# Top-2 mixture: gate rows on four groups of 32 rows, one bias product, and VectorE's choice steps spread between the gated products

## The diff under test

The gates lie in another order: before, 64 transposed gate rows were ordered as (scaled or plain, high or low part, half, expert) and copied as 64 rows and again 32 rows; after, they are ordered as (half, scaled or plain, high or low, expert), so that one half has 32 rows, and all 64 are copied twice, to rows 0 to 63 and 64 to 127. The broadcast of an even unit reads rows 0 to 31 and 32 to 63 for its two halves, that of an odd unit rows 64 to 95 and 96 to 127. The bias is one product of 128 rows in place of two of 32 rows. In TensorE's order the turning of the gates and the bias product come before the two broadcasts. VectorE does one step of the choice after each gated product instead of up to four in a row. The gates come from the second maximum: with the first lowered to 0, the gates are 1/(1+exp(m2)) and exp(m2)/(1+exp(m2)), so the Exp of all 8 logits, the product with it and the sum over them go; ScalarE computes exp(m2) and adds 1, and GpSimd multiplies the second choice by exp(m2). The diff, with most of the preparation of constants left out:

```diff
@@ -1356,9 +1355,10 @@
 def mixture_constants(m, g):
 
     g.rx, g.unit, g.rev = m.sb("rx", [P, TW]), m.sb("unit", [P, P]), m.sb("rev", [P, E1])
-    g.bb, g.bias = m.sb("bb", [ROWS, 2, C]), m.sb("bias", [ROWS, 2, 2 * C], F32R)
-    g.r16, g.hmask = m.sb("r16", [ROWS, G2]), m.sb("hmask", [ROWS, 2])
-    g.sel, g.zero = m.sb("sel", [ROWS, G2, C], F32R), m.sb("zero", [P, 1])
+    g.bb, g.bias = m.sb("bb", [P, 2, C]), m.sb("bias", [P, 2, C], F32R)
+    g.folded_unit, g.r8 = m.sb("folded_unit", [P, GROUP]), m.sb("r8", [P, E1])
+    g.plain4, g.hmask = m.sb("plain4", [P, GROUPS32]), m.sb("hmask", [P, 2])
+    g.sel, g.zero = m.sb("sel", [P, E1, C], F32R), m.sb("zero", [P, 1])
     g.x2 = [[m.sb(f"x2_{u}{i}", [P, N]) for i in range(2)] for u in range(2)]
     g.x2_in = [[m.sem(f"x2i{u}{i}") for i in range(2)] for u in range(2)]
     g.mix_blank, g.mix_folded, g.mix_chain = (m.sem(n) for n in ("mix_blank", "mix_folded", "mix_chain"))
...
+        dve.tensor_copy(g.sel[:], bcast(g.r8[:], 2, C))
...
+        dve.tensor_tensor(g.bb[:], bcast(g.bn[:], 1, 2), bcast(g.hmask[:], 2, C), ALU.mult
+                          ).then_inc(g.mix_chain, 1)
...
+        dve.tensor_copy(g.bias[:], g.bb[:]).then_inc(g.mix_chain, 1)
...
+        dve.tensor_tensor(g.bias[C:P], g.bb[C:P], g.bias[C:P].bitcast(F32), ALU.subtract)
...
@@ -1437,7 +1444,7 @@
     UNITS = 2 * EP
     PAIRS = CHUNKS // 2
     NEVER = -1.0e30
-    LINKS, POOL_LINKS = 9, 4
+    LINKS, POOL_LINKS = 8, 5
     ND_SEM = 4 * 16
     with ExitStack() as ctx:
         m = Mem(nc, ctx, "tm")
@@ -1449,11 +1456,11 @@
 
         V, LV = (m.sb(n, [P, GR]) for n in ("V", "LV"))
         R = [m.sb(f"R{u}", [P, GR]) for u in range(2)]
-        L0, L, EX, A_, F1, F2 = (m.sb(n, [P, GR, E1]) for n in ("L0", "L", "EX", "A", "F1", "F2"))
-        m1, total = m.sb("m1", [P, GR]), m.sb("total", [P, GR])
-        GG = m.sb("GG", [P, 2, 2 * TILES, G2])
-
-        gp = [m.sb(f"gp{u}", [P, 2 * TILES, 2, 2, G2], F32R) for u in range(2)]
+        L0, L, A_, F1, F2 = (m.sb(n, [P, GR, E1]) for n in ("L0", "L", "A", "F1", "F2"))
+        m1, m2, e2, total = (m.sb(n, [P, GR]) for n in ("m1", "m2", "e2", "total"))
+        GG = m.sb("GG", [P, 2, GR, E1])
+
+        gp = [m.sb(f"gp{u}", [P, GR, 2, 2, E1], F32R) for u in range(2)]
         gT = [m.sb(f"gT{i}", [P, N], F32R) for i in range(2)]
         bankA, bankB = m.ps("bankA"), m.ps("bankB")
         po = [m.ps(f"po{i}") for i in range(2)]
@@ -1462,7 +1469,7 @@
         y_st = m.sems("yst", 2)
         s = {n: m.sem(n) for n in (
             "x3", "tiledA", "tiledB", "readA", "readB", "lnv", "rstd", "logits",
-            "logits_used", "scaled", "shifted", "lowered", "exp", "chosen", "weighed", "inverse", "gates",
+            "logits_used", "scaled", "shifted", "lowered", "exp", "plus_one", "chosen", "inverse", "gates",
             "turned", "gcopied", "bcast", "z", "zmm", "y")}
         chain, pool_chain, act_chain = (m.sem(n) for n in ("chain", "pchain", "achain"))
         Xv = g.X[:].rearrange("p (s n) -> p s n", s=2)
@@ -1551,8 +1558,9 @@
                     wait(pe, s["gcopied"], 2 * t + i)
                     wait(pe, s["readB"], min(read, CHUNKS))
                     for v in range(TILES):
+                        r = 2 * (i * TILES + v)
                         last = pe.transpose(bankB[0:C, v * P:v * P + P],
-                                            gp[t % 2][:, i * TILES + v].rearrange("p a l e -> p (a l e)").bitcast(F32),
+                                            gp[t % 2][:, r:r + 2].rearrange("p h a l e -> p (h a l e)").bitcast(F32),
                                             unit[:])
                     last.then_inc(s["turned"], 1)
 
@@ -1562,15 +1570,17 @@
                         wait(pe, s["gcopied"], 2 * t + i + 1)
                     wait(pe, s["z"], t * UNITS + q - 1)
                     for h in range(2):
-                        at, rows = h * E1 + 2 * ep, slice(h * C, h * C + 2 * G2)
-                        last = pe.matmul(pg[q % 2][:, h * N:h * N + N], sel[rows, at:at + 2].rearrange("p e c -> p (e c)"),
+                        at = q % 2 * C + h * GROUP
+                        rows = slice(at, at + GROUP)
+                        last = pe.matmul(pg[q % 2][:, h * N:h * N + N],
+                                         sel[rows, 2 * ep:2 * ep + 2].rearrange("p e c -> p (e c)"),
                                          gT[i][rows], start=True, stop=True)
                     last.then_inc(s["bcast"], 1)
 
-                def biases(t, i, part):
-                    if part == 0:
-                        wait(pe, s["y"], 2 * t + i - 1)
-                    pe.matmul(po[i][:], bias[PLAIN, part], gT[i][PLAIN], start=(part == 0), stop=False,
+                def biases(t, i):
+                    wait(pe, s["gcopied"], 2 * t + i + 1)
+                    wait(pe, s["y"], 2 * t + i - 1)
+                    pe.matmul(po[i][:], bias[:].rearrange("p h c -> p (h c)"), gT[i][:], start=True, stop=False,
                               skip_group_check=True)
 
                 def experts(t, q):
@@ -1586,17 +1596,17 @@
                     for p in range(EP):
                         if now(t):
                             tiles(t, p // 2, p % 2)
+                        if now(ex) and p == 0:
+                            turn_gates(ex, 1, 2 * t)
+                        if now(near) and p == 2:
+                            turn_gates(near, 0, 2 * t + 1)
+                        if now(ex) and p % 2 == 0:
+                            biases(ex, p // 2)
                         for q in (2 * p + 2, 2 * p + 3):
-                            if now(ex) and p % 2 == 0:
-                                biases(ex, p // 2, q % 2)
                             if q < UNITS and now(ex):
                                 broadcast(ex, q)
                             if q >= UNITS and now(near):
                                 broadcast(near, q - UNITS)
-                        if now(ex) and p == 0:
-                            turn_gates(ex, 1, 2 * t)
-                        if now(near) and p == 2:
-                            turn_gates(near, 0, 2 * t + 1)
                         if now(ex):
                             experts(ex, 2 * p)
                             experts(ex, 2 * p + 1)
@@ -1637,15 +1647,22 @@
                     wait(act, s["turned"], n + 1)
                     wait(act, s["zmm"], (n - 1) * EP)
                     act.activation(gT[i][0:C], bankB[0:C, :], ACT.Copy)
-                    act.activation(gT[i][C:C + 2 * G2], bankB[0:2 * G2, :], ACT.Copy).then_inc(s["gcopied"], 1)
+                    act.activation(gT[i][C:P], bankB[0:C, :], ACT.Copy).then_inc(s["gcopied"], 1)
+
+                def exp_second(t):
+
+                    wait(act, chain, t * LINKS + 6)
+                    wait(act, s["gates"], t)
+                    act.activation(e2[:], m2[:], ACT.Exp).then_inc(s["exp"], 1)
+                    act.wait_ge(s["exp"], t + 1)
+                    act.activation(total[:], e2[:], ACT.Identity, bias=1.0).then_inc(s["plus_one"], 1)
 
                 for t in range(STEPS):
                     near, ex = t - 2, t - 3
+                    if now(near):
+                        exp_second(near)
                     if now(ex):
                         copy_gates(ex, 1)
-                    if now(t - 1):
-                        wait(act, s["shifted"], t)
-                        act.activation(EX[:], L[:], ACT.Exp).then_inc(s["exp"], 1)
                     if now(t):
                         read_tiles(t, 0)
                     if now(near):
@@ -1664,31 +1681,31 @@
                 def scale(t):
                     wait(pool, s["rstd"], t + 1)
                     wait(pool, s["logits"], 4 * t + 4)
+                    wait(pool, chain, (t - 1) * LINKS + 7)
                     pool.tensor_tensor(L[:], L0[:], over(R[t % 2][:]), ALU.mult).then_inc(s["logits_used"], 1)
                     pool.wait_ge(s["logits_used"], t + 1)
                     pool.tensor_tensor(L[:], L[:], rbias[:].unsqueeze(1).to_broadcast(wide), ALU.add
                                        ).then_inc(s["scaled"], 1)
 
-                def lower(t, links, done):
+                def lower(t, links, top, done):
 
                     pool.wait_ge(chain, t * LINKS + links)
-                    pool.tensor_tensor(L[:], L[:], over(m1[:]), ALU.subtract).then_inc(s[done], 1)
-
-                def weigh(t):
-                    link = Chain(pool, pool_chain, base=t * POOL_LINKS)
+                    pool.tensor_tensor(L[:], L[:], over(top[:]), ALU.subtract).then_inc(s[done], 1)
+
+                def weigh_second(t):
+                    wait(pool, s["exp"], t + 1)
                     wait(pool, s["chosen"], t + 1)
-                    link(pool.tensor_tensor(F1[:], F1[:], F2[:], ALU.add))
-                    wait(pool, s["exp"], t + 1)
```

(94 more changed lines are left out.)

## What the kernel has to compute

```python
def _L1_ffn_ref(x, router_w, router_b, expert_w, expert_b):
    B, N, D, C, E, K = (8, 4096, 64, 64, 8, 2)
    router_probs = jax.nn.softmax(x @ router_w + router_b, axis=-1)
    top_p, top_i = jax.lax.top_k(router_probs, K)
    top_p = top_p / jnp.sum(top_p, axis=-1, keepdims=True)
    expert_out = jnp.einsum('bnd,edc->bnec', x, expert_w) + expert_b
    gathered = jnp.take_along_axis(expert_out, top_i[..., None], axis=2)
    return jnp.einsum('bnk,bnkc->bnc', top_p, gathered)
...
    x = x + _L1_conv_ref(_ln_c(x), L1_conv_w_ud, L1_conv_w_du, L1_conv_w_lr, L1_conv_w_rl)
    t = _to_tokens(x)
    t = t + _L1_ffn_ref(_ln_t(t), L1_ffn_router_w, L1_ffn_router_b, L1_ffn_expert_w, L1_ffn_expert_b)
    x = _from_tokens(t, x)
```

## Where the time went without the edit

| what | value |
|---|---|
| median of 3 | 2099.27 us (2098.44 to 2100.49) |
| span of the profiled execution | 2093.4 us |
| TensorE matmul, VectorE, ScalarE, GpSimd busy over the span | 95%, 58%, 50%, 29% |
| mixture | from about 1655 us to the end |
| its expert products L1580 | x1024, 249.2 us |
| its gated products L1726 | x256, 301.7 us, 1211 ns each |
| its gate broadcasts L1566 | x512, 100.7 us |
| reciprocals (L1781, one a step) from 1800 to 2000 us | x15, so a step takes about 13.3 us |

### Its profile

One profiled execution on the slowest core, in us unless ns is written; L12 is line 12 of the kernel. 1 busy time (PEld: TensorE's weight loads), 2 busy tenths in 40 slices (PEclk: granted clock), 3 DMA queues, 4 the chain that ended last, 5 costly groups with the idle time before them and its releaser, 6 DMA issues. The chain is left out here.

```text
span 2093.4 us, 42016 instructions
## 1 busy us (share of the span) xinstructions
PE 1989.3 (95%) x14940; PEld 1531.5 (73%) x14940; DVE 1205.2 (58%) x2549; ACT 1036.3 (50%) x2879; POOL 611.9 (29%) x698
## 2 busy tenths in 40 slices
PE   6999993799999989999999999999999799999998
PEld 3555551477777779999999999999999544444443
DVE  5888879566666653222222222232222499999998
ACT  4888874444444413333344444444444455555552
POOL 5888864433222200000000000000000455555551
PEclk9999996699999999999999999999999799999999
DMA  4955540323222200000000000000000366666663
GB/s 114 257 180 177 176 151 16 96 81 99 83 101 90 94 22 1 0 0 0 0 3 0 0 0 0 21 0 0 0 0 0 91 155 158 158 162 158 156 151 87
DMA packets 192679, 159.14 MB, mean 76 GB/s; under 512 B 25848, under 2 KB 159000, under 8 KB 192536
## 3 DMA queue, kind: packets, MB, share of 16 engines
q1 hardware_dynamic: 190840, 156.89, 26.9%
q0 software_dynamic: 512, 0.53, 0.1%
q10 hardware_dynamic: 1184, 0.00, 0.0%
HBM read 56.70 MB, written 67.11 MB: 59 GB/s over the span
## 5 line engine op out<-in xcount | busy, mean ns | idle before, releaser
L1247 PE MATMUL s_ps<-g_ring,g_T 128*128 128x128 f32 x7620 | 852.5, 274 | 7.9 <-DVE g_ring L1294 7.9
L1247 PEld LDWEIGHTS s_ps<-g_ring,g_T 128*128 128x128 f32 x7620 | 851.4, 191 | 8.7 <-DVE g_ring L1294 8.5
L1283 DVE SCALAR_TENSOR_TENSOR g_ring<-s_ps,s_xs 128x128 f32<-128x128 f32 x508 | 148.7, 293 | 416.7 <-PE s_ps L1247 416.7
L1346 ACT ACTIVATE g_X<-g_ring 128x256 f32<-128x256 f32 x254 | 172.1, 678 | 294.4 <-DVE g_ring L1283 294.4
L1726 DVE TENSOR_TENSOR tm_Z<-tm_pg,tm_nd 128x1024 f32<-128x1024 f32 x256 | 301.7, 1211 | 7.3 <-PE tm_pg L1566 6.3
L1580 PE MATMUL tm_po<-tm_Z,g_wexp 128*64 128x512 f32 x1024 | 249.2, 608 | 0.0
L1330 ACT ACTIVATE g_X<-g_ring 64x256 f32 x256 | 106.9, 417 | 203.4 <-DVE g_ring L1283 201.2
L1283 DVE SCALAR_TENSOR_TENSOR g_ring<-s_ps,g_X 128x128 f32<-128x128 f32 x254 | 74.2, 292 | 209.2 <-PE s_ps L1247 209.2
L1662 POOL TENSOR_TENSOR g_X<-g_x,g_X 128x512 f32<-128x512 f32 x64 | 83.0, 1298 | 349.7 <-POOLq L1223 286.0
L1369 POOL MEMSET g_zero<- 128x1 f32 x1 | 0.1, 98 | 574.2 <-POOLq L1223 574.2
L1341 ACT ACTIVATE s_xs<-g_X 128x256 f32<-128x256 f32 x254 | 161.3, 637 | 0.6 <-PEq L1223 0.6
(11 more groups left out here) (282 smaller groups left out, 3037.6 us busy)
## 6 DMA issues: line engine op xcount, KB each, us to landing
tm_nd<-g_X SPq DMA_DIRECT2D x256, 128.0 KB, 2.4
g_X<-in_x SPq DMA_DIRECT2D x128, 128.0 KB, 2.9
x1s<-g_X SPq DMA_DIRECT2D x64, 256.0 KB, 2.1
x1tok<-g_X SPq DMA_DIRECT2D x64, 256.0 KB, 2.4
g_x<-x2s SPq DMA_DIRECT2D x64, 256.0 KB, 3.0
y<-tm_yo SPq DMA_DIRECT2D x128, 128.0 KB, 2.5
g_X<-x1s SPq DMA_DIRECT2D x32, 256.0 KB, 2.8
x2s<-g_X SPq DMA_DIRECT2D x32, 256.0 KB, 2.0
```

What stands on the lines that cost most here:

```text
L1247: last = pe.matmul(out, g.T[i][:, d * P:d * P + P], g.ring[(u - 1) % RING][:, images(c), d:d + 64], start=(d == 0), stop=(d == ND - 1))
L1283: dve.scalar_tensor_tensor(g.ring[n % RING][:, images(c), inner], conv, 0.0, x[:, images(c)], ALU.max, ALU.add).then_inc(y_ready[c], 1)
L1346: act.activation(line(*place(n)), g.ring[n % RING][:, :, inner], ACT.Copy).then_inc(stored, 1)
```

## A guess before measuring

TensorE, never idle, was taken to bound the mixture: broadcasts -0.8 us and bias product +0.4 gave -0.4 a step, -13 us over 32 steps; with VectorE's closer hand-over 2086 us, range 2073 to 2098.

## On the chip

About level: a run takes 0.18% less time than it did.

Over 20 runs of each the kernel after took 2094.06 us (2090.76 to 2097.55), the kernel before 2097.70 us. The ratio is 0.9982 (95% interval 0.9976 to 0.9988): faster by 0.18%, 3.6 us, where 2086 was forecast from 2099.27, 13 us. The two profiled executions differ the other way (spans 2095.7 and 2093.4 us), because the blocks ahead of the mixture, in which nothing but the making of small constants changed, took 6.25 us longer in the profiled execution of the kernel after: its first token tile starts at 1643.31 us against 1637.06.

What follows compares the result with a forecast made beforehand.

Steps and rivals of the forecast that it cites:

- from TensorE's sum to the length of a step: Mixture steps: TensorE's net -0.4 us makes a step 12.9 us; 32 steps give -13 us.
- TensorE sets the pace: Mixture, 32 steps of some 13.3 us: TensorE, busy 100.00 of 100 us, never idle; VectorE busy 97.07.
- the wait for the PSUM tile: Rival: broadcasts don't overlap, each waiting for a gated product; 0.4 us more a step, about 2110 us; slower by over 0.2%: 0.07.
- Four broadcasts side by side: TensorE's gate broadcasts on four row groups: 0.45 us instead of 0.66, four times a step, -0.8 us.
- The single bias product: TensorE: one product over 128 rows takes 0.3 us, two small ones about 0.13 together; twice +0.2, +0.4 us a step.
- VectorE down by about a microsecond: VectorE in a step: gate sum goes (0.32 us), most of ten choice steps fall from 0.32 to 0.16; below TensorE.
- Later gates cost nothing: Mixture: gates come about 2.5 us later than before, read as still ahead of their transposes.
- The constants cost nothing: Ahead of the mixture: constants are made in the last scan's gaps and cost nothing.

## Review

### Why the prediction missed

The forecast was 2086 us, a gain of 13, from a steady step 0.4 us shorter. The gain was 3.6 us, 0.18%, and the steady step became 0.1 us longer (13.35 to 13.44 us).

**Main cause.** The step that failed is the one from TensorE's sum to the length of a step: with net 0.4 us less on TensorE the step was to be 12.9 us, and VectorE, brought below TensorE, was to follow. TensorE's own work did fall, to 12.74 us. But the steady step after the change is not a sum of TensorE's work; it is a loop of both engines. The second two of the four gate broadcasts may start only when the second of two gated products has ended, and VectorE can make these products only when the broadcasts are there. TensorE's shorter work is lost in that wait. The parts of the loop, read from the trace, add up to 6.72 us, and twice that is 13.44. In the rounds with a bias product the four broadcasts took 0.43 us where 0.45 was forecast; in the other rounds they took 0.78 us, more than the 0.66 before, with a weight load that waited for the gated product. With the bias product left out, 0.41 us twice a step, the step fell only from 13.44 to 13.05 us, with VectorE busy 99.3% of the time. A TensorE-bound step would have fallen to 12.6. And where a variant took the choice step (0.20 us) out from between the two gated products without holding VectorE up elsewhere, that short round became 0.19 us shorter.

**TensorE sets the pace.** Only half true before. Its rounds had hardly a wait, but VectorE was just as full: its steps ran one into the other, and the 3% that its busy share left free were mostly the gaps between choice steps that feed each other. In the kernel before, a second pair of broadcasts already started right behind the gated product that it needs (VectorE's product ends at 1854.09 us):

```profile
1854.15 0.49 PE L1566 MATMUL tm_pg<-tm_gT,g_sel 32*128 32x512 f32 x2
```

and that round lasted 3.69 us where its twin lasted 3.61. With GpSimd's first subtraction moved ahead in the kernel before, one choice step took 0.52 us longer, TensorE's work stayed, and the step grew by 0.51 us. VectorE waited for TensorE at one gated product a step, 0.12 us by its start, so a saving on TensorE alone was worth an estimated 0.1 us there. The forecast named the wait for the PSUM tile only as the way to a slower kernel.

**Four broadcasts side by side, 0.2 us less, four times a step.** Right as a saving on TensorE (0.23 us in a long round, and 0.23 in a short one if nothing waited), but the step got little of it. With the four groups alone undone the step was 13.65 us, so they are worth 0.21 us a step, not 0.8. The Trainium skill, "TensorE: Matmul & The Clock Gate", section "The mechanism", says that a weight load overlaps running matmuls only where its row group differs. This trace agrees: the four weight loads took 0.19 us together with four groups and 0.30 with two, and with two the broadcasts took 0.66 us in all instead of 0.43.

**The single bias product, 0.3 us each, 0.2 more than before.** Under-sized: it took 0.41 us (start to start), twice 0.11 us more. The two small products beside the broadcasts had cost 0.13 and 0.04 us; the forecast took the 0.13 for both rounds, and it came from the round in which the broadcasts waited for VectorE. Transposes that no longer stand directly before the expert products took 0.38 us instead of 0.55, which the forecast left unchanged. Round by round: the rounds with a bias product went from 3.69 and 3.61 to 3.58 us, the others from 3.02 to 3.14, in sum +0.1.

**VectorE down by about a microsecond.** Over-sized. Taking its waits out (7.2 us in 15 steps, 0.48 each), VectorE's own work is at most 13.44 - 0.48 = 12.96 us, 0.4 less than before. Counted with the 0.08 us by which VectorE's steps overlap when none of them waits, it is an estimated 12.5 against 13.2. The forecast took 0.16 us, the distance from the reciprocal to the gated product behind it, for what a choice step costs when spread out; a choice step costs 0.20 so. And one choice step falls beside GpSimd's two token additions and takes 0.67 us on average instead of 0.29. That alone doesn't set the step: it falls in one half of the step, and both halves last 6.72 us. In the variant with two choice steps at other places, two of them took 1.19 and 0.83 us and the step grew to 14.39 us. The Trainium skill, "SBUF — State Buffer", section "Who interferes with whom", says that a VectorE instruction with two SBUF inputs contends with a GpSimd one that reads SBUF, and that issue order decides which of them is blocked. The traces agree: it is the choice steps with two SBUF inputs that stretch, and each ends 0.14 to 0.15 us after the GpSimd operation that ran when it started, while the one-input maxima (0.29 us beside the same addition) and the gated products, which read PSUM, keep their times. Spreading still paid a little: with the steps back behind the odd units it was 13.55 us.

**Later gates cost nothing.** Right in the steady steps: no transpose waited for them. In the filling the first transposes waited 2.3 us for GpSimd's gates, which they didn't before; the filling was shorter all the same.

**The constants cost nothing.** Nothing speaks against it: in seven kernels with the new constants the mixture began at 1635.9 to 1643.3 us, in the two with the old ones at 1637.1 and 1640.8.

**What gained the 3.6 us.** Filling and emptying, which the forecast left out. In the traces the filling is 5.0 us shorter and the last step with the emptying 1.3, against 2.4 lost in the steady steps. While the pipeline filled before the change, ScalarE's exponential of all logits waited up to 4.3 us for GpSimd's subtraction, and TensorE's tiles 5.0 us behind it; after it the longest such wait is 1.5 us. Parts of this were tried alone. The exponential put back made the first gated product 1.4 us later and the filling 1.3 us longer, but the kernel not measurably slower (0.9983 of before, give or take 0.0011); the subtraction put ahead in the kernel before made the first product 1.9 us sooner, but the filling no shorter (82.6 us to 82.2). TensorE's clock mixes in: in the kernel before it was granted at 0.50 (1.2 GHz) from 1645.7 to 1669.5 us, after idle gaps, up to 32 us after the first tile; in the one after at 0.50 for 10 us in two pieces, and at 1.00 (2.4 GHz) from 23 us after the first tile on. 3.0 of the 5.0 us lie in the one step that spans this. With the broadcasts on two groups the same step took 15.8 us although the first gated product came as early. How the gain divides between fewer waits and clock stays open.

### What to carry to other kernels

Where two engines are both over 95% busy and pass double-buffered tiles to each other, write the loop (who releases whom, how long to there) before adding up what one of them saves; the saving ends where the partner's chain begins. Before spreading small VectorE steps, look at what GpSimd does at each new moment: in these traces a step with two SBUF inputs cost its own time only where no GpSimd operation was under way when it started, or one about to end. A busy share of 97% doesn't mean 3% to spare: the rest can be gaps between steps that depend on each other. A pipeline of 32 steps has a filling and an emptying whose waits and low clock are worth as much as 0.2 us a step.

### What the runs showed of the hardware that was not expected

- A VectorE step of 128 x 128 with two SBUF inputs took 0.28 us alone and up to 1.19 us on average beside GpSimd's additions of 128 x 512 (1.3 us each). Wherever such a step took over 0.45 us in the mixture, in any of the nine kernels, it ended 0.14 to 0.15 us after the GpSimd operation that was under way at its start (0.53 us left of that operation gave 0.67, 1.04 gave 1.19). A maximum with one SBUF input took 0.29 us beside the same addition.
- Four products of 32 rows on four row groups took 0.43 us to the next work, on two groups 0.66; one product of 128 rows took 0.41.
- The four transposes took 0.38 us with the bias product behind them and 0.55 with the expert products behind them, in both traces with nothing waiting.
- In the filling TensorE ran at the lower clock level for different lengths in kernels with the same first gated product (21.3 and 21.4 us after the first tile): to 23 us after its first tile in the kernel after, to 29 us with the broadcasts on two groups. It comes from single profiles.
